# Three edits in the order of work, the last expert in narrow tiles, and the closing waits on another engine

## Chip, cores and metric

The kernel runs on one core of a Trainium2 chip. The metric is the device time of one execution in microseconds (us), the median of the runs shown.

## What is computed

`x` is 2 x 256 x 32 x 32, that is 2048 tokens of 256 channels. Two blocks follow each other, both with a residual:

```python
x = x + conv_attention(_ln_c(x), ...)        # per image: 1024 tokens
#   g = mean(softmax(x) * x); q = proj(proj(x)); k = proj(proj([g, x])); v = proj([g, x])
#   attn = softmax(q^T k * 128 ** -0.5); out = proj(attn v)        proj: 1x1 conv, scale, bias, relu
t = tokens(x)
gate = softmax(ln(t) @ Wg); topv, topi = top_k(gate, 2)            # 8 experts, two per token
for e in range(8):
    out += (gelu(ln(t) @ W1[e] + b1[e]) @ W2[e] + b2[e]) * score[:, e]    # 256 -> 1024 -> 256
x = t + out
```

Everything is in float32. Matrix products that need the precision are made as three products of a high and a low part each (`product3`: high by high, high by low, low by high).

## The kernel before

Each engine has its own instruction list, written out by hand, and waits on counting semaphores. SyncE only starts loads and stores.

**Attention.** The tokens are four units of 512; a unit of v, q or k is one projection of 512 columns. There are 16 score rows of 128 tokens. In a loop of 17 steps, step s makes the scores of row s on TensorE (six matmuls of 512 columns into two of four PSUM banks, `scores`), VectorE takes the row's maximum (L1004) and changes its sign (L1005), ScalarE makes the exponentials (`exp_row`, L723), TensorE turns the row of step s-1 (`turn`, eight transposes, L1483), ScalarE copies the result as a high part (`pt_high`, L732), VectorE makes the low part (`pt_low`, L1035), and from step 5 on TensorE multiplies with v (`context`). Step 0 also carries projections of the later units, on TensorE and, as `take` (L667), on ScalarE:

```python
# TensorE                          # ScalarE
if step < NBLK: scores(step)       if step < NBLK: exp_row(step)
if step == 0:                      if step == 0:
    turn_v(2)                          take("k1", 3)
    project("k1", 3)                   take("v", 3)
    project("v", 3)                    take("k2", 2)
```

In step 1 TensorE projects k2 of unit 2, then waits until v of unit 3 is taken, as `turn` of row 0 writes its bank. ScalarE and VectorE walk through the same steps in their own order; each waits for its next instruction's inputs only.

**From attention to the gates.** The output projection of a group of four rows is two `out_conv` (six matmuls each), which wait for the context's low part (`context_low`, L1172). VectorE scales, adds the residual (L1063), ScalarE squares, GpSimd makes the inverse deviation, and the normalised tokens are turned in pairs of rows (`turn_tokens`, L1538), copied by ScalarE (L762), and multiplied by the gate's weights (`logits(n)`, 8 columns, L1553). `keep_busy(n)` is n products of ones by ones (two records each, L1597) into a bank that nobody reads. VectorE's `route_gates(half)` begins when four `logits` are done (L1075); it and what follows sort the tokens by expert into tiles, and make `row_in` (which rows a tile gathers) and `bounds` (one word per expert: first tile, tile after the last, number of narrow tiles).

**Experts.** Each expert's tokens fill blocks of 128 rows. An expert's blocks go into tiles of three blocks (wide, 384 rows), and so that no tile is less than two thirds used, up to two of them are narrow (two blocks); the narrow ones come first. A tile n: layer 1 on TensorE (eight column groups j of six matmuls, 384 or 256 columns, L1363 to L1365), Gelu twice on ScalarE (L874, L877), low part on VectorE (L1301), layer 2 on TensorE (eight groups of three matmuls per block, L1732 to L1736). Between layer 2's groups 3 and 4 TensorE turns the gathered rows of tile n+1 (L1675). The first tile of an expert also splits the next expert's weights into high and low parts on ScalarE (L888) and VectorE (L1311). Behind a tile VectorE adds the bias (`y_sum`, L1320) and scales by the score (`y_out`, L1292).

GpSimd per tile: keep the scores of tile t+1 (L571), wait for the turn of tile t+1, copy the indices (L541) and start three gathers for tile t+2 (L546), copy the output's indices (L605), wait for `y_out`, start one scatter with addition per block (L611), move the scores (L576). It does this for the last tiles too, so that it gathers for tiles that don't exist. The first gather copies its indices as well (L552) and starts at L556. At the end:

```python
pool.wait_ge(y_added, ...)     # every scatter landed
pool.wait_ge(x_gathered, ...)  # every gather landed
```

Then each engine drains and all meet; these instructions carry L56.

## Time and profile before

| | |
|---|---|
| median of 3 runs | 394.99 us (392.84 to 395.79) |
| profiled execution | 387.4 us, its span 385.7 us |
| TensorE busy | 353.5 us (92%) |
| VectorE, ScalarE, GpSimd busy | 247.8, 243.1, 169.1 us |
| mean granted clock of TensorE | 0.954 |

The span runs from the first to the last instruction of the profiled execution. The busy share of TensorE is modelled and near full nearly everywhere, so the chain of waits and the idle time ahead of an instruction, in square brackets at a row's end with the engine that ended it, tell more.

### The profile page before, as it was taken

To read this page: it belongs to the slowest core of one execution; us is meant where nothing else is said; L and a number is where in the kernel's file an instruction comes from. 1 tells how busy PE (TensorE), PEld (TensorE's weight loads), DVE (VectorE), ACT (ScalarE), POOL (GpSimd) and SP (SyncE) were. 2 spreads that over 40 slices of the span, in tenths; PEclk is the share of its full clock that TensorE was granted. 3 is DMA by queue.
4 is the path that set the end of the run, shared out by engine and by line. 5 is a ranking of instruction groups with operands and counts; after the bars stand their busy time and mean duration, and the time that the engine had idled before them with its cause. 6 is when DMAs were issued, how large, how long until landed. Compare 5 with 4: busy or idle time off the path is not lost.

```text
span 385.7 us, 8093 instructions
## 1 busy us (share of the span) xinstructions
PE 353.5 (92%) x2352; PEld 319.3 (83%) x2353; DVE 247.8 (64%) x612; ACT 243.1 (63%) x504; POOL 169.1 (44%) x212
## 2 busy tenths in 40 slices
PE   5999988999999988899999999999999999999910
PEld 4445567887889877899999999999999999999910
DVE  5979388798666999673447637766388647735320
ACT  2687567669556775774648657785398756754500
POOL 5800000002023755446436466755667755745560
PEclk9699999999998968999999999999999999999975
DMA  8910000000003486738313282485723931432341
GB/s 266 297 41 2 0 1 2 0 2 0 1 3 110 178 282 231 231 95 263 46 45 43 50 252 52 64 220 174 193 35 66 273 43 43 68 46 43 41 69 14
DMA packets 22539, 37.45 MB, mean 97 GB/s; under 512 B 2432, under 2 KB 17152, under 8 KB 22368
## 3 DMA queue, kind: packets, MB, share of 16 engines
q1 hardware_dynamic: 14896, 25.41, 19.4%
q0 software_dynamic: 7600, 11.61, 17.5%
q14 instruction: 33, 0.27, 0.2%
q8 instruction: 10, 0.16, 0.2%
HBM read 27.64 MB, written 9.37 MB: 96 GB/s over the span
## 4 chain that ended last, share of the span: by engine, by line
PE 75%; DVE 10%; ACT 4%; issue 4%; POOL 3%; DMA 1%; DVEq 0%; ACTq 0%; POOLq 0%
PE banks L1363 12%; PE banks L1365 11%; PE banks L1364 11%; PE banks L1732 9%; PE banks L1734 8%; PE banks L1736 8%; PE banks L1408 5%; PE banks L1483 3%; PE banks L1675 2%; PE banks L1403 1%; POOL out_rows L611 1%; ACT prob L723 1%; DVE hot_q L1137 1%; PE banks L1553 1%; DVE rmax L1004 1%
## 5 line engine op out<-in xcount | busy, mean ns | idle before, releaser
L874 ACT ACTIVATE h_raw<-banks,b1t 128x384 f32<-128x384 f32 (+1 forms) x112 | 61.8, 551 | 69.5 <-PE banks L1365 69.5
L1301 DVE TENSOR_TENSOR h_lo<-h_raw,h_hi 128x384 fp32r<-128x384 f32 (+1 forms) x112 | 55.8, 501 | 66.2 <-ACT h_hi L877 65.2
L611 POOL DMA_INDIRECT out_rows<-y_out,idx_out x36 | 66.3, 1841 | 40.9 <-DVE y_out L1292 31.6
L1732 PE MATMUL banks<-w_hi,h_hi 128*128 128x256 f32 x288 | 82.9, 288 | 0.5 <-DVE h_lo L1301 0.2
L1734 PE MATMUL banks<-w_lo,h_hi 128*128 128x256 f32 x288 | 81.3, 282 | 0.0
L1736 PE MATMUL banks<-w_hi,h_lo 128*128 128x256 f32 x288 | 81.3, 282 | 0.0
L1363 PE MATMUL banks<-x_hi,w_hi 128*128 128x256 f32 (+2 forms) x224 | 69.5, 310 | 1.2 <-DVE x_lo L1331 1.1
L1365 PE MATMUL banks<-x_hi,w_lo 128*128 128x256 f32 (+2 forms) x224 | 68.8, 307 | 0.0
L1364 PE MATMUL banks<-x_lo,w_hi 128*128 128x256 f32 (+2 forms) x224 | 68.8, 307 | 0.0
L877 ACT ACTIVATE h_hi<-banks,b1t 128x384 fp32r<-128x384 f32 (+1 forms) x112 | 61.7, 551 | 0.0
L1732 PEld LDWEIGHTS banks<-w_hi,h_hi 128*128 128x128 f32 x288 | 54.8, 190 | 1.4 <-DVE h_lo L1301 0.9
L546 POOL DMA_INDIRECT xg<-xn_rows,idx_in x45 | 45.4, 1010 | 21.8 <-POOL idx_in L541 12.6
L1736 PEld LDWEIGHTS banks<-w_hi,h_lo 128*128 128x128 f32 x288 | 55.0, 191 | 0.0
L1734 PEld LDWEIGHTS banks<-w_lo,h_hi 128*128 128x128 f32 x288 | 54.9, 191 | 0.0
L1363 PEld LDWEIGHTS banks<-x_hi,w_hi 128*128 128x128 f32 x224 | 42.6, 190 | 2.2 <-issue 2.1
L499 POOL TENSOR_SCALAR rstd<-x_square 128x4 f32<-128x4 f32 x4 | 1.0, 247 | 96.9 <-ACT xn L750 96.9
L1364 PEld LDWEIGHTS banks<-x_lo,w_hi 128*128 128x128 f32 x224 | 42.6, 190 | 0.0
L1365 PEld LDWEIGHTS banks<-x_hi,w_lo 128*128 128x128 f32 x224 | 42.5, 190 | 0.0
L1311 DVE TENSOR_TENSOR w_lo<-w_raw,w_hi 128x512 fp32r<-128x512 f32 x56 | 37.8, 686 | 1.1
L888 ACT ACTIVATE w_hi<-w_raw 128x512 fp32r<-128x512 f32 x56 | 36.4, 672 | 0.0
L1004 DVE TENSOR_REDUCE rmax<-banks 128x1 f32<-128x1024 f32 x16 | 19.5, 1221 | 13.4 <-PE banks L1365 13.4
L732 ACT ACTIVATE pt_hi<-banks 128x512 fp32r<-128x512 f32 x32 | 17.3, 594 | 13.4 <-PE banks L1483 13.3
(221 smaller groups left out, 654.3 us busy)
## 6 DMA issues: line engine op xcount, KB each, us to landing
w_raw<-in_w SPq DMA_DIRECT2D x16, 1024.0 KB, 7.9
xn_rows<-xn SPq DMA_DIRECT2D x2, 1056.0 KB, 4.8
x<-in_x_tok SPq DMA_DIRECT2D x4, 512.0 KB, 5.3
out_rows<-x SPq DMA_DIRECT2D x1, 2048.0 KB, 9.3
b2b<-in_b SPq DMA_DIRECT2D x1, 1024.0 KB, 4.7
xg<-xn_rows,idx_in POOLq DMA_INDIRECT x45
out_rows<-y_out,idx_out POOLq DMA_INDIRECT x36
out_rows<-x POOLq DMA_DIRECT2D x1, 384.0 KB
```

The lines of the kernel that those rows point to most:

```text
L546: pool.indirect_dma_start(xg[:, i, :], None, xs_d, bass.IndirectOffsetOnAxis(ap=idx_in[:, i:i + 1], axis=0)).then_inc(x_gathered, 16)
L611: pool.indirect_dma_start(out_d, bass.IndirectOffsetOnAxis(ap=idx_out[:, i:i + 1], axis=0), y_out[:, i, :], None, compute_op=ALU.add).then ...
L874: act.activation(h_raw[j % RING][:, 0:w], banks[:, j % RING, 0:w], ACT.Gelu, bias=bias)
L877: act.activation(h_hi[:, j, 0:w], banks[:, j % RING, 0:w], ACT.Gelu, bias=bias).then_inc(gelu_done, 1)
L1301: dve.tensor_tensor(h_lo[:, j, 0:w], h_raw[j % RING][:, 0:w], h_hi[:, j, 0:w].bitcast(F32), ALU.subtract).then_inc(h_split, 1)
L1311: dve.tensor_tensor(w_lo[(e + 1) % 2][:, c], w_raw[(e + 1) % 2][:, c], w_hi[(e + 1) % 2][:, c].bitcast(F32), ALU.subtract).then_inc(w_spli ...
L1363: pe.matmul(out, a_hi, b_hi, start=start, stop=False)
L1364: pe.matmul(out, a_hi, b_lo, start=False, stop=False)
L1365: return pe.matmul(out, a_lo, b_hi, start=False, stop=stop)
L1732: pe.matmul(out, h_hi[:, j, r], w_hi[e % 2][:, c], start=j == 0 and i < 2, stop=False, skip_group_check=True)
L1734: pe.matmul(out, h_hi[:, j, r], w_lo[e % 2][:, c], start=False, stop=False, skip_group_check=True)
L1736: return pe.matmul(out, h_lo[:, j, r], w_hi[e % 2][:, c], start=False, stop=j == HJ - 1, skip_group_check=True)
```

## The change

1. The last expert's blocks all go into narrow tiles (b // 2 tiles; with an odd number of blocks the last tile is wide). The word in `bounds` has wider fields for it, one small VectorE instruction is added, and each engine loops over narrow tiles there.
2. The two closing waits go from GpSimd to VectorE, behind its last instruction.
3. The first gather reads its indices from `row_in` itself, without the copy.
4. In step 0, the scores, maximum and exponentials of row 1 come ahead of v of unit 3 on TensorE and ScalarE, and behind `vt_low(2)` on VectorE.
5. Behind `logits(0)` stand `keep_busy(5)` and both `out_conv` of the last group, and only then `logits(1)`.

```diff
@@ expert_bounds
-            first = nc.s_assert_within(word // 1024, 0, TMAX - 1, ...)
-            after = nc.s_assert_within(word % 1024 // 32 + word % 2, 1, TMAX, ...)
-            narrow = nc.s_assert_within(word % 32 // 8, 0, 2, ...)
+            first = nc.s_assert_within(word // 2048, 0, TMAX - 1, ...)
+            after = nc.s_assert_within(word % 2048 // 64 + word % 2, 1, TMAX, ...)
+            narrow = nc.s_assert_within(word % 64 // 4, 0, 2 if e < E - 1 else MBLK // 2, ...)
@@ GpSimd, first_gather
-                pool.tensor_copy(idx_first[:, :], row_in[:, 0, :]).then_inc(idx_in_set, 1)
-                pool.wait_ge(idx_in_set, 1)
+                pool.sem_inc(idx_in_set, 1)
                 pool.sem_inc(gathers_begun, 1)
                 for i in range(WIDE):
                     pool.indirect_dma_start(xg_first[:, i, :], None, xs_d,
-                                            bass.IndirectOffsetOnAxis(ap=idx_first[:, i:i + 1], axis=0)
+                                            bass.IndirectOffsetOnAxis(ap=row_in[:, 0, i:i + 1], axis=0)
                                             ).then_inc(first_gathered[i], 16)
@@ GpSimd, experts (ScalarE and VectorE alike)
-                with pool.If(narrow // 2):
-                    tile(second(t0), e, 2)
-                rest = pool.snap(t0 + 1 + narrow // 2, max_val=TMAX)
+                if e < E - 1:
+                    with pool.If(narrow // 2):
+                        tile(second(t0), e, 2)
+                    rest = pool.snap(t0 + 1 + narrow // 2, max_val=TMAX)
+                else:
+                    rest = pool.snap(nc.s_assert_within(t0 + narrow + (narrow == 0), 1, TMAX, ...))
+                    with pool.If(narrow > 1):
+                        with pool.Fori(second(t0), rest) as t:
+                            tile(t, e, 2)
                 with pool.If(rest < t1):
                     with pool.Fori(rest, t1) as t:
                         tile(t, e, WIDE)
                 t0 = t1
-
-            pool.wait_ge(y_added, pool.snap(added, min_val=16, max_val=48 * TMAX))
-            pool.wait_ge(x_gathered, (t1 + 1) * (16 * WIDE))
@@ ScalarE, steps
-                if step < NBLK:
+                if step < NBLK and step != 1:
                     exp_row(step)
                 if step == 0:
                     take("k1", 3)
+                    exp_row(1)
                     take("v", 3)
                     take("k2", 2)
@@ VectorE, steps
-                if step < NBLK:
+                if step < NBLK and step != 1:
                     row_max(step)
...
                 if step == 0:
                     vt_low(2)
+                    row_max(1)
@@ VectorE, number of tiles per expert
-            meanwhile(dve.tensor_scalar(parts_i[:, 0, :], parts_i[:, 2, :], 43.0, 86.0, ALU.mult, ALU.add), 5)
+            dve.tensor_scalar(parts_i[:, 0, 0:E - 1], parts_i[:, 2, 0:E - 1], 43.0, 86.0, ALU.mult, ALU.add
+                              ).then_inc(dve_step, 1)
+            steps[0] += 1
+            meanwhile(dve.tensor_scalar(parts_i[:, 0, E - 1:], parts_i[:, 2, E - 1:], 64.0, 0.0, ALU.mult, ALU.add), 5)
             meanwhile(dve.tensor_scalar(parts_i[:, 0, :], parts_i[:, 0, :], 7, None, ALU.logical_shift_right), 6)
@@ VectorE, end
             y_scaled(t0 - 1, E - 1)
+
+            dve.reg_alu(added, added, last_blocks, ALU.add)
+            dve.wait_ge(x_gathered, (t0 + 1) * (16 * WIDE))
+            dve.sem_inc(all_landed, 1)
+            dve.wait_ge(y_added, dve.snap(added, min_val=16, max_val=48 * TMAX))
+            dve.sem_inc(all_landed, 1)
@@ TensorE, steps
-                if step < NBLK:
+                if step < NBLK and step != 1:
                     scores(step)
                 if step == 0:
                     turn_v(2)
                     project("k1", 3)
+                    scores(1)
                     project("v", 3)
@@ TensorE, behind the steps
             logits(0)
+            keep_busy(5)
             out_conv(3, 0)
+            out_conv(3, 1)
             logits(1)
-            out_conv(3, 1)
             turn_tokens(2)
```

The other lines of the diff follow the word's new fields (a factor of 4 and of 16 in place of 8 and 4, 64 for 32, 2048 for 1024, and so on in `keep_bounds`, which hands TensorE its loop bounds) and drop `idx_first`.

## Rows read from the trace of the kernel before

**Rows 1.** The page: the chain's shares by engine, and the granted clock in 40 slices of 9.64 us.
```profile
PE 75%; DVE 10%; ACT 4%; issue 4%; POOL 3%; DMA 1%; DVEq 0%; ACTq 0%; POOLq 0%
...
PEclk9699999999998968999999999999999999999975
```

**Rows 2.** Start of attention: the chain (start us, us, what), then timelines of ScalarE, TensorE, VectorE.
```profile
43.51 3.44 PE banks L1408 x8
...
49.23 0.78 ACT k2r L667
...
44.62 1.11 ACT L723 ACTIVATE prob<-banks,rneg 128x1024 f32<-128x1024 f32 x1 [0.48 <-DVE rneg L1005]
...
49.90 1.07 ACT L732 ACTIVATE pt_hi<-banks 128x512 fp32r<-128x512 f32 x2
...
52.82 1.08 ACT L732 ACTIVATE pt_hi<-banks 128x512 fp32r<-128x512 f32 x2 [0.75 <-PE banks L1483]
...
52.13 1.09 PE L1483 MATMUL banks<-ident,prob 128*128 128x128 f32 x8 [0.67 <-ACT prob L723]
...
48.37 1.23 DVE L1004 TENSOR_REDUCE rmax<-banks 128x1 f32<-128x1024 f32 x1 [3.18 <-PE banks L1365]
```

**Rows 3.** Behind logits 0: timeline, a stretch's clock (PEclk, third from the end), chain.
```profile
115.10 0.95 PE L1553 MATMUL banks<-w_g,xt 128*128 128x8 f32 x8
116.67 0.39 PE L1363 MATMUL banks<-wo_hi,ctx_hi 128*128 128x256 f32 x1 [0.62 <-DVE ctx_lo L1172]
...
118.00:120.00 2.00, 2.00 (x11) 2.00 (x12) 1.41 (x6) 0.67 (x4) 1.16 (x2) 0.54 0.60 250
...
120.04 1.69 PE banks L1538 x8
...
123.53 1.66 PE banks L1597 x14
...
123.57 0.22 DVE L1075 COPY lg<-banks 128x64 f32<-128x64 f32 x1 [1.71 <-PE banks L1553]
```

**Rows 4.** The first gather: timeline of GpSimd.
```profile
148.22 0.18 POOL L552 COPY idx_first<-row_in 128x3 uint32<-128x3 uint32 x1 [2.45 <-DVE row_in L1253]
149.34 1.14 POOL L556 DMA_INDIRECT xn<-xn_rows,idx_first  x1 [0.94 <-POOL idx_first L552]
```

**Rows 5.** The last tiles: TensorE's first matmul of two tiles, and its last (chain).
```profile
320.17 0.28 PE L1363 MATMUL banks<-x_hi,w_hi 128*128 128x256 f32 x1
...
332.50 0.43 PE L1363 MATMUL banks<-x_hi,w_hi 128*128 128x384 f32 x1
...
367.60 0.13 PE banks L1736
```

**Rows 6.** GpSimd's timeline over the last tiles.
```profile
324.11 3.13 POOL L611 DMA_INDIRECT out_rows<-y_out,idx_out  x1 [3.02 <-DVE y_out L1292]
...
331.97 0.53 POOL L571 COPY score_next<-xg 128x24 f32<-128x24 f32 x1 [0.25 <-POOL score L576]
...
343.13 0.20 POOL L571 COPY score_next<-xg 128x24 f32<-128x24 f32 x1 [0.26 <-POOL score L576]
...
363.65 0.19 POOL L541 COPY idx_in<-row_in 128x3 uint32 x1 [2.49 <-PE banks L1675]
...
368.27 0.20 POOL L605 COPY idx_out<-row_out 128x3 uint32 x1
370.68 1.65 POOL L611 DMA_INDIRECT out_rows<-y_out,idx_out  x1 [2.21 <-DVE y_out L1292]
...
374.54 1.56 POOL L611 DMA_INDIRECT out_rows<-y_out,idx_out  x1 [0.30 <-issue]
```

**Rows 7.** The end: instructions of L56 (durations in ns, first start), and DMA behind 378 us.
```profile
L56 POOLq EVENT_SEMAPHORE  x2: 17/17/17, 385.5 to 385.6; - x2
...
L56 DVEq DRAIN  x1: 916/916/916, 368.9 to 368.9; - x1
...
L56 POOLq DRAIN  x1: 6855/6855/6855, 378.6 to 378.6; - x1
...
378.00:380.00 2.00, 0.00 (x0) 0.00 (x0) 0.00 (x0) 0.00 (x0) 0.00 (x0) 0.50 0.00 0
```

More of the change, by code:

```diff
@@ L348, in expert_bounds @@
             why = "VectorE counts at most TMAX tiles, and at most two narrow ones in an expert"
[L349 to L351 removed]
+            first = nc.s_assert_within(word // 2048, 0, TMAX - 1, skip_runtime_bounds_check_because=why)
+            after = nc.s_assert_within(word % 2048 // 64 + word % 2, 1, TMAX, skip_runtime_bounds_check_because=why)
+            narrow = nc.s_assert_within(word % 64 // 4, 0, 2 if e < E - 1 else MBLK // 2,
+                                        skip_runtime_bounds_check_because=why)
             return first, after, narrow
@@ L621, in _ @@
                     tile(t0, e, WIDE)
-                with pool.If(narrow // 2):
-                    tile(second(t0), e, 2)
-                rest = pool.snap(t0 + 1 + narrow // 2, max_val=TMAX)
+                if e < E - 1:
[3 more added lines that the diff above has]
+                else:
+                    rest = pool.snap(nc.s_assert_within(t0 + narrow + (narrow == 0), 1, TMAX, skip_runtime_bounds_check_because="the last expert's narrow tiles come first"))
+                    with pool.If(narrow > 1):
+                        with pool.Fori(second(t0), rest) as t:
+                            tile(t, e, 2)
                 with pool.If(rest < t1):
@@ L916, in _ @@
                     tile(t0, e, WIDE, True)
-                with act.If(narrow // 2):
-                    tile(second(t0), e, 2, False)
-                rest = act.snap(t0 + 1 + narrow // 2, max_val=TMAX)
+                if e < E - 1:
+                    with act.If(narrow // 2):
+                        tile(second(t0), e, 2, False)
+                    rest = act.snap(t0 + 1 + narrow // 2, max_val=TMAX)
+                else:
+                    rest = act.snap(nc.s_assert_within(t0 + narrow + (narrow == 0), 1, TMAX, skip_runtime_bounds_check_because="the last expert's narrow tiles come first"))
+                    with act.If(narrow > 1):
+                        with act.Fori(second(t0), rest) as t:
+                            tile(t, e, 2, False)
                 with act.If(rest < t1):
@@ L1258, in _ @@
             then(dve.scalar_tensor_tensor(empty[:, :, :], table, 0.0, spare_row[:, :, :], ALU.is_equal, ALU.mult))
-            dve.scalar_tensor_tensor(bounds[:, 0:E], word[:, :], 8.0, steer[:, :], ALU.mult, ALU.add
+            dve.scalar_tensor_tensor(bounds[:, 0:E], word[:, :], 4.0, steer[:, :], ALU.mult, ALU.add
                                      ).then_inc(bounds_ready, 1)
@@ L1348, in _ @@
                     _, next_t1, next_narrow = expert_bounds(dve, e + 1)
-                with dve.If(narrow // 2):
-                    tile(second(t0), e, 2, False, e)
-                rest = dve.snap(t0 + 1 + narrow // 2, max_val=TMAX)
+                if e < E - 1:
+                    with dve.If(narrow // 2):
+                        tile(second(t0), e, 2, False, e)
+                    rest = dve.snap(t0 + 1 + narrow // 2, max_val=TMAX)
+                else:
+                    rest = dve.snap(nc.s_assert_within(t0 + narrow + (narrow == 0), 1, TMAX, skip_runtime_bounds_check_because="the last expert's narrow tiles come first"))
+                    with dve.If(narrow > 1):
+                        with dve.Fori(second(t0), rest) as t:
+                            tile(t, e, 2, False, e)
                 with dve.If(rest < t1):
@@ L1751, in keep_bounds @@
             def keep_bounds(word, n):
-                first, short, narrow = word // 1024, word % 1024 // 32, word % 32 // 8
+                first, short, narrow = word // 2048, word % 2048 // 64, word % 64 // 4
                 pe.reg_mov(first_tile[n], first)
```

13 lines of the change are left out of this document (5 added, 8 removed).

## Prediction, made before the change was run

> **What bounds the kernel now.** I read the chain of waits first: of the chain that ends last, 75% of the span is TensorE, 10% VectorE, 4% ScalarE, 4% "issue" and 3% GpSimd [rows 1]. So an edit is worth something only where it shortens TensorE's stream or a hand-over in the chain. The change has five edits, so the chain was read again in the stretch of each: the start of attention, its end, the first gather, the last expert's tiles, and the end of the program. In [rows 2] the reader is to see that the chain leaves TensorE for ScalarE and VectorE at 49.2 us, through k2 of unit 2 and the probabilities of row 0, and that the maximum of row 1 is no part of it. In [rows 3] he is to see TensorE at half its clock in a stretch where the chain is on it. In [rows 5, 6] the expert tiles keep TensorE full to 367.7 us, and from there the chain is y_sum, y_out, three scatters on GpSimd. In [rows 7] nothing moves by DMA after 378, yet GpSimd's closing drain runs from 378.6 for 6.86 us, to 385.4 of 385.7.
>
> The profiled execution took 387.4 us, 1.7 more than its span, and the runs have a median of 394.99, 7.6 above it. The sum is made against 387.4, and its difference is put on the median. A measurement of this kernel can tell about 1% (3.95 us) from no change.
>
> **Last expert in narrow tiles.** The reference's inputs send 720 rows to the last expert: six blocks of 128. Before, these are two wide tiles, 332.50 to 367.73, 35.2 us; after, three narrow ones with the same layer-2 matmuls and 144 shorter layer-1 matmuls in place of 96. A narrow tile of the trace, 320.17 to 332.50, takes 12.33 [rows 5]; three would be 37.0, +1.8. That one still splits the next expert's weights and turns three blocks for the tile after it, and the last expert's tiles do neither. If the cost went by blocks alone, it would be 35.2, +0. I take +0.5, nearer to the lower end for that reason. The new loop and its tests are register work on ScalarE, VectorE and GpSimd ahead of a tile, hidden by TensorE's layer 2 of the tile before; uncovered, it would be some tenths a tile, within these bounds.
>
> The end gains on the other side. Before, the first scatter of the last tile starts at 370.68, released by y_out, the third starts at 374.54 and takes 1.56, to 376.10 [rows 6]: one scatter costs (374.54 - 370.68)/2 = 1.93. A narrow tile has two. But GpSimd also gathers for a tile that doesn't exist: the three gathers set off at 363.65, the index copy behind them ends at 368.27 + 0.20, and all that is counted from the turn of the next tile, behind which 24 layer-2 matmuls are left instead of 36. Twelve at about 0.12 make 1.5 (12.33 over the 96 of a narrow tile is 0.128, turns and stalls included), so the turn comes 0.5 + 1.5 = 2.0 later, the index copy ends at 370.5, and with the 0.94 that an indirect DMA shows behind such a copy [rows 4] the first scatter starts at 371.4, now held by GpSimd's own gathers and not by y_out. The second ends at 371.4 + 1.93 + 1.6 = 374.9, 1.2 before the third did.
>
> **Closing waits on VectorE.** GpSimd no longer waits for y_added and x_gathered, and nothing is queued behind those waits on VectorE but its own drain, which took 0.92 [rows 7]. GpSimd's drain can start when its last copy is issued, about 375.1 instead of 378.6, and ends at 382.0 if it takes its 6.86 whatever is in flight; before it ended at 385.46. The two edits together: -3.4. The trace has no drain with scatters still in flight, so the other bound is that the 6.86 begin at the landing, 378.6 - 376.10 = 2.5 behind the last scatter: 384.3, -1.2. I take -3.4, as the drain of before ran wholly after the landing and so can't be a wait for data; each DMA issued on GpSimd may have its share in it, and three more gathers would add little.
>
> **First gather without its copy.** The copy starts at 148.22 and takes 0.18, the first gather at 149.34, 0.94 behind it [rows 4]. Gone is the copy with its release, about 0.3, as the gather still needs its own start behind row_in. The gather is on the chain. Against it: one more small VectorE instruction, as the last expert's tile count is computed apart, under 0.1. Sum -0.2.
>
> **Score row 1 ahead of v of unit 3.** TensorE does the same work; row 1's maximum moves up by the matmuls of one projection, half of 3.44, so 1.72: from 48.37 to 46.65. Nobody was late for it. What moves back is v's take on ScalarE, which now stands behind the exponentials of row 1: maximum to 46.65 + 1.23 = 47.88, 0.2 for the sign change (an estimate), exponentials 1.11 (as row 0's at 44.62), to 49.2, then v's take, 0.78 as k2's, to 50.0 [rows 2]. TensorE's turn of row 0 writes the bank that v leaves, waits for that take, and starts at about 50.1. A turn and the copy of its result lie 52.82 - 52.13 = 0.69 apart, so row 0's first pt_high starts at 50.8 instead of 49.90: +0.9. From there the chain is as before (pt_low, k2's split, row 2's maximum), all 0.9 later. The 0.67 that TensorE waits for row 1's exponentials at 52.13 vanishes, but behind the new hole, with VectorE next. Bounds: 0 if later steps have that slack, +1.2 if the releases are slow. I take +0.9.
>
> **Behind logits 0.** Both out_conv of the last group now run back to back, and five idle products fill the wait for ctx_low. Before, TensorE waited 0.62 there (116.67), then the granted clock fell, mean 0.54 over 118 to 120 [rows 3]: at half clock ran the second out_conv and the turns of tokens 2 and 3, 1.69 for eight transposes. VectorE's gates of half 0 wait 1.71 for logits 3 to end and start at 123.57. After, 14 records of the idle products take 1.66 [rows 3], so ten take 1.19 from about 116.0: the first out_conv starts at 117.1, 0.4 later. At full clock the second out_conv saves 0.7 and the eight transposes 0.85. That is -1.15, and of it TensorE loses some 0.25 waiting for the copies of the turned tokens: -0.9 at logits 3, from where VectorE and TensorE go on as before. Logits 1 moves behind the second out_conv; nobody waits for it alone, as the gates take four logits at once. Bounds: -1.15; or +0.4 if the fall only moves or was not there.
>
> **Sum:** -3.4 - 0.2 + 0.9 - 0.9 = -3.6. From 387.4 that is 383.8; from the median, **391.4 us**.
>
> **Rivals.**
> *The drain isn't hidden.* It takes its 6.86 from the landing of the last scatter. For it: it stands beside DMA work in no row. Against it: it began when nothing moved. The sum is then -1.4: 393.6.
> *Row 1 moves for nothing.* If the 0.9 are slack by the time TensorE is the bound again, the sum is -4.5: 390.5. Against it: from k2's take at 49.23 to pt_high at 49.90 the chain has no break, and what follows it there is VectorE, which has no gap to give.
> *The clock falls behind the new hole.* v's late take leaves TensorE a hole of about 1.1 us before row 0's turn. A hole of 0.62 stood ahead of the fall at 118; one of 0.67 at 52.13 did not bring one, the clock line shows 9 there [rows 1 to 3]. A fall like that at 118 would slow about 3.4 us of work, 1.7 at most: 393.1. The Trainium skill ("TensorE: Matmul & The Clock Gate", What's actually happening) has the clock throttled by default and released by recent activity; by that rule it would be the hole and not the work that decides here, and the row at 52.13 doesn't agree, as that hole cost nothing.
> *GpSimd bounds the narrow tiles (slower).* One round of GpSimd, gathers and two scatters without a wait, took 343.13 - 331.97 = 11.16, and a narrow tile of TensorE 11.9 to 12.3, so it just keeps up. But beside a weight split one scatter took 3.13 instead of 1.6 [rows 6]. With both of a tile so slow the round is 14.2, 2.3 over TensorE's, and three tiles make the last scatter 6.9 later: 398.3, slower than before. It decides from a round of 12 us on. Against it: the last expert splits no weights. The Trainium skill ("SBUF — State Buffer", Who interferes with whom) has GpSimd fully blocked while certain VectorE instructions hold a shared port; where it names the cause of the 3.13 us rightly, the last expert is safe from all but y_out.
>
> **How the numbers follow.** Forecast 0.47, drain not hidden 0.18, row 1 free 0.15, clock 0.08, GpSimd's round 0.07, none of these 0.05. Low end: row 1 free and the lower bounds of tiles and gates, 390.5 - 0.5 - 0.25 = 389.75, and 0.75 for the median of a few runs that spread by 2.95: 389.0. High end: drain not hidden with the upper bounds of the tiles (+1.3) or of the gates (+1.3), 393.6 + 1.3 and a part of the other: 395.5. Faster by over 1% means under 391.0: two fifths of the forecast, most of the row 1 case, a little of the rest, 0.32. Slower by over 1%, over 398.9, is part of GpSimd's round: 0.05. Within 1%: 0.63.
>
> **What would show it.** Right: GpSimd's drain starts within 0.5 us of its last copy, lasts 6 to 7.5, and no DMA moves in its second half; three narrow tiles in 35 to 37 us; the first of the last two scatters waits for the index copy and not for y_out; row 0's pt_high at about 50.8; the second out_conv at full clock, and the gates' first VectorE copy late by row 1's 0.9 and early by 0.9, near 123.6; the first gather at most 1 us behind row_in. Wrong: a drain of 9 us or more, a fall of the clock near 50, TensorE idle between the last narrow tiles, or pt_high still at 49.9.

## Result and the profile after the change

The changed kernel takes 385.40 us in the median of 20 runs (384.53 to 389.50); the kernel before, in 20 runs beside them, 391.44 (386.51 to 395.79). The ratio is 0.9918, 95% interval 0.9889 to 0.9947, that is 3.2 us faster (2.1 to 4.3). The interval compares only runs within 1.5% of each kernel's fastest, which leaves out before's runs above 392.3, so the ratio of the medians, 0.985 or -6.0 us, is lower. The forecast was 391.4 in a range of 389.0 to 395.5: the time lies 3.6 us below the range. The three runs of before that the prediction had, 392.84 to 395.79, turned out to be the three highest of the 20.

The profiled execution of the changed kernel took 389.5 us (span 387.8), the longest of its 20 runs and 2.1 longer than the profiled one of before. So whole spans can't be compared here, only stages, each measured from a mark of its own.

The page of the changed kernel answers [rows 1] like this (shares of the chain by engine, the granted clock in 40 slices):

```profile
PE 80%; DVE 7%; ACT 5%; issue 4%; POOL 2%; POOLq 1%; DVEq 1%; ACTq 0%
...
PEclk9599999999998756899999999999999999999995
```

TensorE's share rose from 75% to 80%. The slices with 8, 7, 5, 6 and 8 between 116 and 165 us (8, 9, 6, 8 and 9 there in before) are where this execution lost time: from the gates to row_in it took 28.0 us, in before 24.6.

The start of attention, timelines of TensorE and ScalarE, answers [rows 2]:

```profile
42.30 0.79 PE L1389 MATMUL banks<-k_hi,q_hi 128*128 128x512 f32 x1
...
51.18 0.66 PE L1509 MATMUL banks<-ident,prob 128*128 128x128 f32 x4 [0.84 <-ACT vr L670]
...
49.26 1.11 ACT L726 ACTIVATE prob<-banks,rneg 128x1024 f32<-128x1024 f32 x1 [1.58 <-DVE rneg L1015]
...
50.36 0.77 ACT L670 ACTIVATE vr<-banks,vbias,aff 128x512 f32<-128x512 f32 x1
...
51.88 1.09 ACT L735 ACTIVATE pt_hi<-banks 128x512 fp32r<-128x512 f32 x2
```

Row 1's exponentials come first, v's take stands behind them, TensorE's turn waits 0.84 us for that take, and the first pt_high starts 9.58 us behind the first score matmul of row 0 (51.88 - 42.30). In before it was 8.78 (49.90 - 41.12).

Behind logits 0, timelines of TensorE and VectorE, for [rows 3]:

```profile
117.06 0.95 PE L1579 MATMUL banks<-w_g,xt 128*128 128x8 f32 x8
117.87 1.36 PE L1623 MATMUL banks<-ones 128*128 128x128 f32 x10
118.99 0.36 PE L1389 MATMUL banks<-wo_hi,ctx_hi 128*128 128x256 f32 x1
...
125.08 0.23 DVE L1085 COPY lg<-banks 128x64 f32<-128x64 f32 x1 [1.74 <-PE banks L1579]
```

A stretch of TensorE (its length, busy time with matmuls, granted clock, DMA share, GB/s):

```profile
118.00:130.00 12.00, 11.75 (x79) 0.75 0.24 89
```

There is no hole ahead of the output pair any more, yet the clock falls a little later, mean 0.75 over these twelve us. The first gather, [rows 4]:

```profile
154.09 1.14 POOL L556 DMA_INDIRECT xn<-xn_rows,row_in  x1 [3.94 <-DVE row_out L1275]
```

It starts 1.05 us behind row_in, which the chain shows at 152.80 for 0.24; in before it was 1.19 (row_in ended at 148.15). The last expert's three tiles and the last matmul, [rows 5]:

```profile
337.14 0.38 PE L1389 MATMUL banks<-x_hi,w_hi 128*128 128x256 f32 x1
...
349.56 0.38 PE L1389 MATMUL banks<-x_hi,w_hi 128*128 128x256 f32 x1
...
361.60 0.28 PE L1389 MATMUL banks<-x_hi,w_hi 128*128 128x256 f32 x1
...
373.43 0.28 PE L1764 MATMUL banks<-w_hi,h_lo 128*128 128x256 f32 x1
```

They take 12.42, 12.04 and 12.11, 36.6 in all for the 35.2 of two wide ones. Some 0.25 of it comes back, as the tile ahead turns two blocks for the next one and not three. GpSimd at the end, [rows 6]:

```profile
371.09 0.19 POOL L542 COPY idx_in<-row_in 128x3 uint32 x1 [1.34 <-PE banks L1703]
...
375.71 0.19 POOL L605 COPY idx_out<-row_out 128x3 uint32 x1
378.18 1.62 POOL L611 DMA_INDIRECT out_rows<-y_out,idx_out  x1 [2.28 <-issue]
380.10 1.57 POOL L611 DMA_INDIRECT out_rows<-y_out,idx_out  x1 [0.30 <-issue]
381.13 0.76 POOL L576 COPY score<-score_next 128x24 f32<-128x24 f32 x1
```

And the closing instructions (durations in ns), [rows 7]:

```profile
L56 POOLq DRAIN  x1: 8000/8000/8000, 379.5 to 379.5; - x1
L56 DVEq DRAIN  x1: 17/17/17, 384.0 to 384.0; - x1
```

The last four us, the DMA share second from the end:

```profile
384.00:388.00 4.00, 0.00 (x0) 0.00 (x0) 0.00 (x0) 0.00 (x0) 0.00 (x0) 0.50 0.00 0
```

GpSimd's drain is issued at 379.5, while scatters are in flight; VectorE passes its waits and drains at 384.0, so the last data landed just before; GpSimd's drain ends at 387.5, 3.5 behind VectorE's and 5.65 behind the end of its last copy. The program ends 14.05 us behind TensorE's last matmul (387.76 - 373.71), in before 17.94 (385.65 - 367.72).

### The profile page after: what moved, and what is told of

Read it like the earlier page. It is cut to its first block, busy times and chain, and to the rows that moved or that the text cites. A ratio compares the mean times of both kernels' runs of the same rounds, so it can differ in the third digit from the quotient of the medians.

```text
span 387.8 us, 8358 instructions
## 1 busy us (share of the span) xinstructions
PE 360.7 (93%) x2410; PEld 326.6 (84%) x2411; DVE 250.8 (65%) x625; ACT 246.6 (64%) x521; POOL 171.6 (44%) x218
## 4 chain that ended last, share of the span: by engine, by line
PE 80%; DVE 7%; ACT 5%; issue 4%; POOL 2%; POOLq 1%; DVEq 1%; ACTq 0%
PE banks L1389 11%; PE banks L1391 11%; PE banks L1390 11%; PE banks L1760 9%; PE banks L1762 8%; PE banks L1764 8%; PE banks L1434 5%; PE banks L1623 4%; PE banks L1509 3%; PE banks L1579 2%; PE banks L1703 2%; DVE rmax L1014 1%; PE banks L1429 1%; PE banks L1614 1%; ACT prob L726 1%
## 5 line engine op out<-in xcount | busy, mean ns | idle before, releaser
L878 ACT ACTIVATE h_raw<-banks,b1t 128x256 f32<-128x256 f32 (+1 forms) x120 | 64.0, 533 | 68.4 <-PE banks L1391 68.4
L1315 DVE TENSOR_TENSOR h_lo<-h_raw,h_hi 128x256 fp32r<-128x256 f32 (+1 forms) x120 | 56.8, 478 | 66.1 <-ACT h_hi L881 65.1
L1389 PE MATMUL banks<-x_hi,w_hi 128*128 128x256 f32 (+2 forms) x240 | 72.4, 302 | 1.2 <-DVE x_lo L1345 1.1
L1390 PE MATMUL banks<-x_lo,w_hi 128*128 128x256 f32 (+2 forms) x240 | 71.6, 299 | 0.0
L1391 PE MATMUL banks<-x_hi,w_lo 128*128 128x256 f32 (+2 forms) x240 | 71.6, 298 | 0.0
L881 ACT ACTIVATE h_hi<-banks,b1t 128x256 fp32r<-128x256 f32 (+1 forms) x120 | 64.0, 533 | 0.0
L547 POOL DMA_INDIRECT xg<-xn_rows,idx_in x48 | 47.8, 997 | 23.3 <-POOL idx_in L542 13.5
L1389 PEld LDWEIGHTS banks<-x_hi,w_hi 128*128 128x128 f32 x240 | 45.7, 190 | 2.2 <-issue 2.1
L1390 PEld LDWEIGHTS banks<-x_lo,w_hi 128*128 128x128 f32 x240 | 45.7, 191 | 0.0
L1391 PEld LDWEIGHTS banks<-x_hi,w_lo 128*128 128x128 f32 x240 | 45.6, 190 | 0.0
## 6 DMA issues: line engine op xcount, KB each, us to landing
out_rows<-x POOLq DMA_DIRECT2D x1, 384.0 KB
```

The source lines that it names most:

```text
L547: pool.indirect_dma_start(xg[:, i, :], None, xs_d, bass.IndirectOffsetOnAxis(ap=idx_in[:, i:i + 1], axis=0)).then_inc(x_gathered, 16)
L878: act.activation(h_raw[j % RING][:, 0:w], banks[:, j % RING, 0:w], ACT.Gelu, bias=bias)
L881: act.activation(h_hi[:, j, 0:w], banks[:, j % RING, 0:w], ACT.Gelu, bias=bias).then_inc(gelu_done, 1)
L1315: dve.tensor_tensor(h_lo[:, j, 0:w], h_raw[j % RING][:, 0:w], h_hi[:, j, 0:w].bitcast(F32), ALU.subtract).then_inc(h_split, 1)
L1389: pe.matmul(out, a_hi, b_hi, start=start, stop=False)
L1390: pe.matmul(out, a_hi, b_lo, start=False, stop=False)
```

## Experiments

Six sets of runs, each with its own runs of before beside it; set 1 is the result. The median of before moves by 3.6 us between them: 391.44 (20 runs), 387.96 (29), 391.21 (23), 391.55 (17), 388.37 (29), 391.03 (22), the last two on the same chip. Names: *close* is the waits on VectorE, *narrow* the tiles.

### Set 2: one part alone

Each kernel is before with the hunks of one part of the diff shown ahead, unchanged:

```
behind logits 0:            closing waits:                       score row 1:
  logits(0)                 -pool.wait_ge(y_added, ...)          -if step < NBLK:
+ keep_busy(5)              -pool.wait_ge(x_gathered, ...)       +if step < NBLK and step != 1:
  out_conv(3, 0)            +dve.wait_ge(x_gathered, ...)             project("k1", 3)
+ out_conv(3, 1)            +dve.wait_ge(y_added, ...)           +    scores(1)
  logits(1)                                                           project("v", 3)
- out_conv(3, 1)                                                 (so on ScalarE and VectorE)
```

> The kernel before with the order behind logits 0 alone (five idle products, both output pairs, then logits 1). Theory A (the forecast: one fall of the granted clock avoided): 0.9 us faster than before, ratio about 0.998, and the runs' times spread as before's do, over some 9 us. Theory B (the falls behind the end of attention are what the 6.0 us between the medians of 20 runs are made of, and this edit takes them away in most executions): median 3 to 6 us lower, ratio 0.985 to 0.992, mean granted clock of most runs 0.966 or more as in the changed kernel, where the profiled execution of before has 0.954.

Measured: 389.61 (12 runs) against 387.96, ratio 1.0031 (1.0001 to 1.0062): no gain, more likely 1.2 us slower. Both theories fall. Mean clocks 0.946 to 0.963, as before's.

> The kernel before with the two closing waits on VectorE alone. Forecast: GpSimd's closing drain starts within 0.5 us of its last copy, lasts 6 to 7.5 us and the program ends 2.5 to 3 us nearer to TensorE's last matmul, 15 to 15.5 us behind it instead of 18.0; ratio 0.992 to 0.994. Rival (the drain counts from the landing of the last scatter): it ends 6.9 us behind the landing as before, nothing gained, 18 us behind the last matmul, ratio 1.00. The profile of the changed kernel shows a third: there the drain ended 5.7 us behind the last copy and 3.6 behind the landing, which would make about 14.5 to 15 us here.

Measured: 385.40 (6 runs), ratio 0.9925 (0.9897 to 0.9953). The end of its profile, GpSimd's last copy, and then the drains:

```profile
377.39 0.79 POOL L577 COPY score<-score_next 128x24 f32<-128x24 f32 x1
```

```profile
L56 POOLq DRAIN  x1: 11382/11382/11382, 373.7 to 373.7; - x1
L56 DVEq DRAIN  x1: 17/17/17, 380.3 to 380.3; - x1
```

The drain was issued at 373.7, but ends at 385.06: 6.88 behind the end of the last copy (378.18) and 4.8 behind VectorE's, which follows the landing. So here, with wide last tiles, the 6.86 us are counted from where GpSimd's own queue is empty, and the rival of a drain that isn't hidden falls for this kernel. The program ends 15.71 us behind the last matmul, 2.2 better, where 15 to 15.5 was expected.

> The kernel before with narrow tiles in the last expert alone; the closing waits stay on GpSimd. Forecast: TensorE 0.5 us longer, last scatter 1.7 us nearer to the last matmul, sum 1.2 us faster, ratio 0.997. From the profile of the changed kernel: TensorE 1.1 us longer (36.3 us from the first matmul of the last expert to the last, 35.2 before), last scatter 0.4 us nearer, sum 0.7 us slower, ratio 1.002. Rival (GpSimd's round bounds the tiles): TensorE idle between them, some us slower.

Measured: 386.52 (12 runs), ratio 0.9971 (0.9934 to 1.0008). TensorE takes 212.8 us from the first expert matmul to the last (before 211.6, *close* 211.7): +1.1. But the end is 3.4 shorter, 14.53 behind the last matmul, and not for the scatters. GpSimd's first scatter of the last tile, and the drain:

```profile
375.11 1.62 POOL L612 DMA_INDIRECT out_rows<-y_out,idx_out  x1 [2.28 <-issue]
```

```profile
L56 POOLq DRAIN  x1: 3874/3874/3874, 381.1 to 381.1; - x1
```

Its closing waits are GpSimd's, nothing moves when the drain starts, and it takes 3.87 instead of 6.86. Nobody had expected that. The first scatter starts 2.28 behind the index copy without a wait that the profile shows, as in the changed kernel.

> The kernel before with score row 1 ahead of v of unit 3 alone. Forecast: row 0's first take of the turned probabilities 0.9 us later against the first score matmul of row 0 (8.3 us behind it in before, 9.1 to 9.2 here), nothing of it given back before the end of attention, 0.9 us slower, ratio 1.002. Rival (slack): 0 by the end of attention. Rival (a fall of the clock behind the new hole): clock at half near 50 us and 1.7 us more.

Measured: 387.84 (12 runs), ratio 1.0006 (0.9982 to 1.0029): in the time nothing can be told. In the profile (TensorE's first score matmul of row 0, ScalarE's first pt_high) it is plain:

```profile
40.71 0.80 PE L1365 MATMUL banks<-k_hi,q_hi 128*128 128x512 f32 x1
...
50.30 1.09 ACT L732 ACTIVATE pt_hi<-banks 128x512 fp32r<-128x512 f32 x2
```

9.59 us from one to the other, 8.78 in before. From that pt_high to logits 0 it is 65.2 us in both: nothing is given back. The clock stayed up near 50.

### Set 3: the changed kernel without one part

> The changed kernel without the new order behind logits 0 (no idle products, logits 1 between the two output pairs, as before). The forecast has this part at -0.9 us, so without it the kernel should be 0.9 us slower than the changed one, ratio to before 0.994. The run of the part alone gave +1.2 us (1.0031, 1.0001 to 1.0062), by which this kernel should be the faster one, ratio 0.988 to 0.990.

Edit: the three lines behind logits 0 as in before. Measured: 386.76 (12 runs) against 391.21, ratio 0.9922 (0.9883 to 0.9961), as the changed kernel. Its profile and that of the kernel without the last gathers (below, new order) happen to have no fall of the clock there, so the order's own price is seen. Old order, then new, timelines of TensorE and VectorE and the stretch of TensorE:

```profile
115.81 0.95 PE L1579 MATMUL banks<-w_g,xt 128*128 128x8 f32 x8
117.39 0.39 PE L1389 MATMUL banks<-wo_hi,ctx_hi 128*128 128x256 f32 x1 [0.62 <-DVE ctx_lo L1182]
...
123.08 0.22 DVE L1085 COPY lg<-banks 128x64 f32<-128x64 f32 x1 [1.33 <-PE banks L1579]
```

```profile
118.00:130.00 12.00, 11.75 (x106) 1.00 0.16 67
```

```profile
116.53 0.95 PE L1585 MATMUL banks<-w_g,xt 128*128 128x8 f32 x8
118.46 0.36 PE L1395 MATMUL banks<-wo_hi,ctx_hi 128*128 128x256 f32 x1
...
124.09 0.22 DVE L1091 COPY lg<-banks 128x64 f32<-128x64 f32 x1 [1.28 <-PE banks L1585]
```

```profile
118.00:130.00 12.00, 11.75 (x105) 1.00 0.20 79
```

From logits 0 to the gates 7.27 us in the old order, 7.56 in the new: +0.3, the delay of the first output pair by the idle products (1.93 behind logits 0 for 1.58). The old order, with its hole of 0.62, kept the clock at 1.00. So the hole alone doesn't bring the fall.

> The changed kernel without the move of score row 1. Forecast: 0.9 us faster than the changed one, ratio to before 0.989 to 0.990; the trace of the changed kernel shows the later pt_high (0.8 us) kept to the end of attention. Rival (the run of the part alone, +0.2 us with 1 us either way, as slack in the mean): ratio 0.992 as the changed kernel.

Measured: 386.53 (12 runs), ratio 0.9895 (0.9857 to 0.9934), lower than the changed kernel's by what was expected, but well inside the intervals. The profile has 8.78 us again between first score matmul and pt_high.

> The changed kernel without GpSimd's last three gathers, those of a tile that does not exist (in the last expert GpSimd gathers for tile t+2 only where tile t+1 exists). If the last scatters are held by GpSimd's own gathers, as the forecast says, the first of them starts 0.8 us behind the end of the wait for y_out, 1.0 us earlier than in the changed kernel (1.80 us behind it there), and the program ends 1.0 us nearer to TensorE's last matmul (14.1 there). If y_out alone holds them, the start stays 1.8 us behind that wait and nothing moves. The drain may change with the number of DMAs that GpSimd has issued: 85 here as in the kernel before (6.86 us there from an idle start), 88 in the changed one (5.65 behind its last copy).

```
- pool.wait_ge(xg_turned, t + 2)          + if e < E - 1: (as before)
- gather(t + 2)                           + else: with pool.If(t + 1 < t1): (the same two lines)
```

Measured: 385.24 (6 runs), ratio 0.9877 (0.9833 to 0.9921). GpSimd at the end, and its drain:

```profile
372.99 1.59 POOL L617 DMA_INDIRECT out_rows<-y_out,idx_out  x1 [5.16 <-DVE y_out L1312]
...
375.87 0.78 POOL L576 COPY score<-score_next 128x24 f32<-128x24 f32 x1
```

```profile
L56 POOLq DRAIN  x1: 9138/9138/9138, 374.4 to 374.4; - x1
```

VectorE waits for three gathers fewer in this kernel too. The first scatter starts 0.8 behind y_out, the last copy ends 6.89 behind the last matmul instead of 8.18: the gathers did hold the scatters. Not by the index copy alone: in the changed kernel it ended at 375.90 and y_out at 376.34, so at 0.8 behind y_out the scatter would have started at 377.1, and it started at 378.18. What the rest of its 2.28 us is, the profile doesn't show. But the drain now ends 6.88 behind that copy instead of 5.65, and the program 13.99 behind the last matmul instead of 14.05. What the scatters gain the drain takes back.

> The kernel before with three small gathers more on GpSimd, issued near 19 us where it is idle and landed long before the first expert: 88 DMAs of GpSimd instead of 85, the end of the program as before. Theory D1 (the closing drain walks all the DMAs that the engine issued): 88 times 81 ns, 7.1 us. Theory D2 (it clears what has piled up since some earlier clearing, which three DMAs more push behind the last gathers): 3.9 us as with the narrow tiles alone, where the 88 DMAs left 3.87. Theory D3 (narrow tiles shorten it for another reason, as their scatters): 6.86 as before.

Measured: one run, 388.04. The drain:

```profile
L56 POOLq DRAIN  x1: 6977/6977/6977, 379.1 to 379.1; - x1
```

6.98 from an idle start: 0.12 for three DMAs, 41 ns each. D2 falls, and so does the count of 81 ns each. At 41 ns each the 85 DMAs of before would make 3.5 of the 6.86 us, an estimate from this one difference.

### Set 4: both moves alone, and two versions

> The changed kernel once more, beside the runs below. By its stages at full clock it should be 1.9 us faster than before (end of the program 2.9, first gather 0.1, row 1 0.8 the other way, logits 0.3 the other way), ratio 0.995. If its runs also spend 6 to 10 us less at half clock than before's, as the mean clocks of the first 20 runs say, 4 to 6 us by the medians, ratio 0.985 to 0.992.

Measured: 386.91 (6 runs: three at 384.7 to 385.0, three at 388.8 to 389.2) against 391.55, ratio 0.9858 (0.9797 to 0.9919).

> The kernel before with the two moves ahead of the experts alone: score row 1, and the order behind logits 0. By the stages seen so far (0.8 and 0.3 us longer) 1.1 us slower, ratio 1.003, and mean clocks as before's, 0.95 to 0.955. Rival (the two together take falls of the clock away): mean clock of most runs 0.960 or more, 1 to 3 us faster, ratio 0.992 to 0.998.

Edit: the hunks of score row 1 and of logits 0 in before. Measured: 391.49 (12 runs), ratio 1.0003 (0.9971 to 1.0035): no gain, and 1.1 us can't be told from it. Its clocks are higher than before's (median 0.959 to 0.950) without any gain in time. The same stretch of TensorE as above, in its profile:

```profile
118.00:130.00 12.00, 11.75 (x78) 0.73 0.24 89
```

The new order without a hole, and a longer fall than in [rows 3]: the edit doesn't take the fall away. Of the nine profiles with the new order in all sets, four have it at half clock for nearly 7 us between 121 and 131 us, two for half as long, three not at all; of the eleven with the old order nine for half as long, two not at all. From logits 0 to row_in the old order takes 32.0 to 33.7 us in them, 33.2 in the mean, the new one 32.3 to 36.0, 34.1 in the mean: slower by 0.9 with its falls, in a few profiles that differ by more than that among themselves.

> The changed kernel without the move of score row 1 and without the last three gathers for a tile that does not exist. If the 0.8 us of row 1 count in the time: 0.8 us faster than the changed kernel in the median, ratio to before 0.002 lower. If row 1's place rather decides on the clock: 1 us slower than the changed kernel or more, with mean clocks near 0.957.

Measured: 387.12 (6 runs, 383.58 to 390.81), ratio 0.9834 (0.9770 to 0.9898): by the ratio 0.002 below the changed kernel, by the median 0.2 us above it. These runs can't tell.

> The changed kernel without the last three gathers, and with five gathers of full rows on GpSimd near 19 us, where it is idle. In the kernels with 88 such DMAs at the end the first scatter of the last tile started 1.8 us behind its wait, and the drain was 1.2 to 3 us shorter. If the engine clears what its DMAs left once that has filled some store, the five extra ones bring this ahead of the last tile: the first scatter starts 0.8 us behind its wait and the drain ends 4 to 5.7 us behind the last copy (6.9 without the extra ones), the program 12 to 13 us behind TensorE's last matmul instead of 14.0. If the short drain has another cause: 6.9 and 14.0.

```
+ for i in range(5):
+     pool.indirect_dma_start(more[:, :], None, x_tok_d, <128 rows>).then_inc(more_moved, 16)
+     pool.wait_ge(more_moved, 16 * i + 16)
```

Measured: 385.80 (6 runs), ratio 0.9866 (0.9805 to 0.9926). The drain ends 7.08 behind the last copy, the program 14.26 behind the last matmul: about 40 ns for each of the five DMAs and nothing else. The theory of a store that clears once a number of DMAs has filled it falls, as 90 didn't bring it about. Why the drain is 3 us shorter with narrow tiles and with the last gathers stays open.

### Set 5: without both moves, and before against itself

> The changed kernel without both moves ahead of the experts (score row 1 and the order behind logits 0 as before): the narrow tiles, the closing waits and the first gather. Stage by stage it should be 2.9 us faster at the end and 0.1 at the first gather, -3.0, ratio 0.992, and 1.1 us faster than the changed kernel. If the 5 to 6 us between the medians come with these parts and not with the moves (the moves alone measured 1.0003), ratio 0.985 or below. If they come from falls of the clock that the moves take away, 0.992, and slower than the changed kernel.

Measured: 384.59 (6 runs, 383.38 to 386.05) against 388.37, ratio 0.9860 (0.9801 to 0.9918); by the medians -3.8 us. It isn't slower than the changed kernel (below), which speaks against falls that the moves take away. The closing drains of its profile:

```profile
L56 POOLq DRAIN  x1: 7943/7943/7943, 375.2 to 375.2; - x1
L56 DVEq DRAIN  x1: 17/17/17, 379.7 to 379.7; - x1
```

GpSimd's drain ends 3.51 us behind the start of VectorE's, and so it does, within 2 ns, in all seven profiles with narrow tiles, last gathers and the waits on VectorE, while it ends 5.58 to 5.65 behind the last copy there. In *close* and the three narrow kernels without the last gathers (and without extra ones) it is the other way round: 6.88 behind the copy in each, 4.70 to 4.79 behind VectorE's. So in the changed kernel the drain ends by the landing, as the rival "the drain isn't hidden" had it, but with 3.5 us instead of 6.86.

> The changed kernel beside the one without both moves, on the same chip. Stage by stage -1.9 us, ratio 0.995; by the runs so far 0.986 to 0.992, with runs near 385, 387 and 389 us.

Measured: 385.19 (12 runs), ratio 0.9920 (0.9878 to 0.9961). The kernel without the moves is 0.6 us below the changed one: the direction of the stages, less than the intervals can tell.

> The same as the first kernel of this call, and without the last three gathers for a tile that does not exist. In the two kernels that left them out the end came 14.0 and 14.3 us behind TensorE's last matmul, as with them, so the same time as the first kernel: within 0.3% of it.

Measured: 386.24 (12 runs), ratio 0.9912 (0.9868 to 0.9956); 14.00 behind the last matmul, as expected. The time was not within 0.3% of the first kernel but 0.4% above it (386.24 for 384.59), which the intervals allow.

> The kernel before against itself: nothing changed. Ratio 1.000; how far it lies from that, and how the 12 or so runs divide between the groups near 387.7, 389.3, 391.3 and 395 us, is what a difference of medians can be worth here. Within 0.3% of 1 if the interval says what it should.

Measured: 388.81 (12 runs), ratio 0.9989 (0.9945 to 1.0034): seven runs from 387.3 to 389.2, five from 391.1 to 391.7. Its profile fell among the five (391.06) and runs within 0.23 us of the first profile of before up to 294 us. Then, in timelines of GpSimd, VectorE and TensorE:

```profile
295.13 5.08 POOL L546 DMA_INDIRECT xg<-xn_rows,idx_in  x1 [0.30 <-issue]
300.22 0.40 POOL L605 COPY idx_out<-row_out 128x3 uint32 x1
...
294.62 0.68 DVE L1311 TENSOR_TENSOR w_lo<-w_raw,w_hi 128x512 fp32r<-128x512 f32 x1
...
299.43 0.69 DVE L1311 TENSOR_TENSOR w_lo<-w_raw,w_hi 128x512 fp32r<-128x512 f32 x1
...
302.57 0.36 PE L1675 MATMUL banks<-ident,xg 128*128 128x128 f32 x1 [2.29 <-DMA xg<-xn_rows,idx_in]
```

And the stretch of TensorE around it:

```profile
300.00:306.00 6.00, 3.71 (x20) 0.73 0.40 144
```

The same gather in the first profile of before:

```profile
295.08 1.21 POOL L546 DMA_INDIRECT xg<-xn_rows,idx_in  x1 [0.30 <-issue]
```

One gather of GpSimd took 5.08 us instead of 1.21, while VectorE's splits of weights and of h followed each other with no gap above 0.04 us (294.62 to 300.58); it ended at 300.21, 0.8 behind the first such gap. TensorE had to wait 2.29 us for its rows and then ran on at half clock for a while: 3.65 us later in all, and never caught up. The Trainium skill ("SBUF — State Buffer", Who interferes with whom) says that a VectorE instruction with two inputs in SBUF contends with a GpSimd instruction that reads SBUF; by that rule this gather, which reads its indices there, can be held by the splits, and the trace of this execution agrees. But in the first profile the same splits stood without a gap beside the same gather (294.80 to 300.56), and it took 1.21: what decides between the two isn't shown.

### Set 6: the meeting of gather and splits taken away

> The kernel before, where VectorE, in the first tile of expert 5 and ahead of its first weight split, also waits for GpSimd's index copy that stands behind the three gathers. In the profile of the kernel before against itself one of those gathers took 5.08 us (1.21 in the first profile) beside VectorE's unbroken run of splits, TensorE then waited 2.29 us and ran the next 3.4 us at half clock. If that is what makes the group of runs at 391 to 392 us (3.7 above 387.5), the group is gone: nearly all runs at 386 to 390, median near 387.8 plus what the wait itself costs, 0 to 1.5 us (VectorE stands still for up to 1.7 us there). If falls of the clock ahead of the experts make that group, it stays, 4 or more of 12 runs.

```
  y_scaled(t - 1, prior)
+ if e == 5:
+     dve.wait_ge(idx_out_set, t)
```

Measured: 389.98 (12 runs) against 391.03, ratio 1.0036 (0.9991 to 1.0081). The wait isn't free: TensorE stands still for it, and in this profile the clock falls behind the hole (TensorE, then a stretch):

```profile
297.89 0.39 PE L1734 MATMUL banks<-w_hi,h_hi 128*128 128x256 f32 x1 [1.72 <-DVE h_lo L1301]
```

```profile
298.00:302.00 4.00, 4.00 (x22) 0.60 0.42 118
```

Of before's 22 runs here 12 are above 390.9; of these 12 two are above 390.8, at 393.6, though each pays for the hole. That speaks for the gather as a cause of the upper group, but the hole and a fall of its own make it no proof.

> The kernel with the narrow tiles, the closing waits and the first gather, and without the two moves ahead of the experts, with the same wait of VectorE. If the wait costs TensorE nothing: 384 to 385 us in the median with no runs above 387; if it costs what VectorE stands still, 1 to 1.5 us more; ratio to before 0.985 to 0.990.

Measured: 387.07 (12 runs), ratio 0.9932 (0.9888 to 0.9975): outside of what was expected, and by the medians 2.5 us above the kernel without the wait (384.59, in set 5). Six of the 12 runs are above 387, three of them at 390.3 to 390.5, 3.8 above the profiled one: an upper group is left with the wait in place, so this gather isn't its only cause. TensorE has the same hole, and no fall:

```profile
298.06 0.39 PE L1758 MATMUL banks<-w_hi,h_hi 128*128 128x256 f32 x1 [1.68 <-DVE h_lo L1313]
```

```profile
298.00:302.00 4.00, 3.94 (x32) 1.00 0.45 135
```

So a hole of 1.7 us at the same place brings a fall in one execution and none in another. With the gathers out of the way, a scatter was held in this profile:

```profile
299.81 4.35 POOL L611 DMA_INDIRECT out_rows<-y_out,idx_out  x1 [0.30 <-issue]
```

The scatter there took 2.14 us in the profile of before with the same wait, and the 4.35 cost TensorE no wait. No version here beats the changed kernel by more than the intervals allow; the one without both moves (384.59 beside 385.19) and the one without row 1's move come nearest.

## Why the prediction was wrong

**The step that failed: "its difference is put on the median".** The sum was made on an execution of 387.4 and then added to the median of three runs, 394.99, with 0.75 us allowed for that median's error. The same kernel's medians over 17 to 29 runs lie at 388.0 to 391.6, and its single runs from 386.0 to 395.8. The base was 3.55 too high by the 20 runs of the result, and the range ended above the time that its own difference gives on the profiled execution (387.4 - 3.6 = 383.8). With 391.44 as base the forecast would have been 387.8, still 2.4 above the 385.4.

**The difference.** -3.6 was forecast; -3.2 (-4.3 to -2.1) by the ratio, -6.0 by the medians. That the first two agree doesn't make the sum right. Its terms, as the stages of the profiles show them:

| term | forecast | profiles |
|---|---|---|
| narrow tiles on TensorE | +0.5 (0 to +1.8) | +1.1 |
| end behind the last matmul (17.9 before) | 14.0, so -3.9 | 14.05, so -3.9 |
| first gather | -0.2 | -0.1 |
| row 1 ahead of v | +0.9 | +0.8 |
| behind logits 0 | -0.9 (-1.15 to +0.4) | +0.3 at full clock |
| sum | -3.6 | -1.8 |

*Narrow tiles:* +1.1 instead of +0.5. They split no weights and turn fewer blocks, and still took 12.04 to 12.42 for the 12.33 of the one in before; that discount was the error.

*Closing waits:* that the drain counts its 6.86 us from the empty queue is shown by *close* alone, but not so in the changed kernel, where it ends 3.51 behind the point where VectorE sees the last landing. Alone the narrow tiles bring 3.4 us of the end, by a drain of 3.87 that nobody forecast, and the closing waits 2.2; together 3.9. That the end's -3.9 came out as forecast is luck: the last scatter ended 8.0 behind the last matmul and not 6.7 (the first of two started 2.28 behind the index copy, not 0.94), and the drain ended 5.9 behind that scatter and not 7.1. The forecast had the gathers as what holds the scatters; without them the scatters came 1.3 earlier, as the mechanism says, and the end of the program didn't.

*First gather:* its 0.14 isn't found at the first expert matmul, which comes 8.0 us behind row_in in the mean of the nine profiles with the copy and of the eleven without.

*Row 1:* +0.8 of +0.9, by the mechanism named: v's take behind the exponentials, TensorE's 0.84 of waiting for it, nothing given back. The rivals "moves for nothing" and "clock falls behind the new hole" have nothing for them in a profile.

*GpSimd bounds the narrow tiles* didn't happen: no idle time of TensorE above 0.12 us within them, and no scatter of theirs above 1.62 us. That the last expert is safe from all but y_out doesn't follow, though: its splits of h (L1315) read two inputs from SBUF as the weight splits do.

*Behind logits 0* was wrong in sign. The first output pair starts 0.35 later, as forecast (0.4). The gain was to come from a fall of the clock at 118 that one execution showed behind a hole of 0.62. Other executions of that order keep full clock behind the same hole, and the new order without the hole falls for longer in four profiles of nine; with its falls it is 0.9 slower to row_in in the mean, and alone it measured 1.2 us slower. The bound "+0.4 if the fall only moves" was the case to take.

**What stays open.** The stages sum to -1.8, a ratio of 0.995; the ratios of three sets give -3.1 to -5.6 for the changed kernel (0.992, 0.9918, 0.986), and the interval of the first takes 0.995 in, those of the other two don't. The rest seems to be in how executions divide: before has many runs near 391.5, the changed kernel most near 385 and some near 389. The share changes from set to set, 3 of before's 29 runs above 390.5 in set 2 and 14 of 17 in set 4; in set 2 *close* came out at 2.6 us by the medians for 2.2 by its stage, *narrow* at 1.4 for 2.3. A gather held up as in set 5 makes 3.65 us, and falls between 118 and 158 us up to 3 (from the gates to row_in it is 24.5 to 28.0 us in the profiles). Falls of nearly 7 us behind logits 0 were seen with the new order alone, which would make the changed kernel slower; a held gather was seen once, in before. The moves alone measured 1.0003, and the kernel without them keeps the gain (0.986). So what is more than 1.8 more likely comes with the narrow tiles, the closing waits and the first gather, but by what way isn't shown; none of the profiles of the changed kernels has a gather held up, and profiles are few.

## What to carry to other kernels

Where single runs spread by more than the change is worth, put the difference on the execution whose trace the terms come from, and let the range reach from there to the median that is shown. A fall of the clock seen in one execution is a property of that execution until a second trace has it at the same place: cost an edit at full clock and take the fall as spread. When a closing drain is the last thing, look where its engine's own queue runs empty; work that shortens what stands ahead of it can come back in the drain. Two edits of the same end don't add up: alone they brought 2.2 and 3.4 us, together 3.9.

## What the runs showed of the hardware

- GpSimd's closing drain takes 6.86 us from an idle start in six profiles of kernels with wide last tiles. With scatters in flight it ended 6.88 behind the engine's last copy in four profiles (*close*, and narrow tiles without the last gathers), so it didn't first wait for the landing there. About 41 ns more for each further DMA (6.98 with three more).
- With narrow last tiles and the gathers behind them the drain takes 3.87 from an idle start. With scatters in flight it ends 3.51 behind VectorE's passing of the last landing, within 2 ns in seven profiles, and 5.58 to 5.65 behind the last copy. Why is unexplained.
- In those kernels the first scatter of the last tile starts 1.84 us behind the end of y_out, without the last gathers 0.81.
- One gather on GpSimd stretched from 1.21 to 5.08 us beside a run of VectorE's two-input splits without a gap above 0.04 us, in one of two executions of the same kernel whose engines were within 0.23 us of each other up to there. In the other the same run stood beside it and did nothing.
- The clock's falls aren't bound to the program: at 118 us in one execution of an instruction order, at 123 in another, absent in a third; of two holes of 1.7 us at 298 us one had a fall behind it and one had none. The Trainium skill ("TensorE: Matmul & The Clock Gate", What's actually happening) has recent activity release a throttle that is there by default; these runs don't contradict that, but a single hole doesn't tell here whether the clock will fall.
